# Second attention: softmax results taken later on VectorE, x normalised by ScalarE, another order of exponentials and evictions on ScalarE

## The edit

- `norm`, which writes the normalised x (`xn`), moves from VectorE to ScalarE. There it is an activation with the scale rstd and the bias `centre` = -mean * rstd; VectorE makes `centre` once for all 16 batches, when all four groups of rstd are there. Before, the first `norm` needed only the first of the four groups.
- On ScalarE the exponentials of batch b+1 stand later in the step: the first one behind the evictions of x transposed and of the first half of the queries, the others one place later each, and the fourth one in the next step, behind its first eviction of transposed probabilities.
- On VectorE `finish` and `row_stats` of batch b-1 stand later: `finish` behind the third group's `find_low` and the second group's `invert`, `row_stats` at the end of the step.

```diff
@@ start of the second attention
+        centre = t.sb("centre", [128, B])
...
+        centre_ready = t.sem("centre_ready")
@@ ScalarE
+            def norm(b, q):
+                if not early(b, 2):
+                    act.wait_ge(xnT_made, b - 1)
+                at = slice(b, b + 1) if isinstance(b, int) else bass.ds(b, 1)
+                nc.scalar.activation(xn[q][:, :], k.x[:, b, :], ACT.Identity, bias=centre[:, at],
+                                     scale=k.rstd[:, at]).then_inc(xn_ready, 1)
+
             def step(i, par):
                 b, q = 2 * i + par, par
                 before, ahead, following = runs(b, -1), runs(b, 2), runs(b, 1)
+                if ahead:
+                    norm(b + 2, q)
                 take_pT(b, 0)
-                if following:
-                    exponentials(b + 1, 1 - q, 0)
+                if not early(b, 1):
+                    exponentials(b, q, 3)
                 if before:
                     take_o(b - 1, 1 - q, 1)
                 if ahead:
...
                 if ahead:
                     take_q(b + 2, q, 0)
                 if following:
+                    exponentials(b + 1, 1 - q, 0)
+                take_pT(b, 2)
+                if following:
                     exponentials(b + 1, 1 - q, 1)
-                take_pT(b, 2)
                 if ahead:
                     take_q(b + 2, q, 1)
-                if following:
-                    exponentials(b + 1, 1 - q, 2)
                 take_o(b, q, 0)
                 take_pT(b, 3)
                 if following:
-                    exponentials(b + 1, 1 - q, 3)
-
+                    exponentials(b + 1, 1 - q, 2)
+
+            act.wait_ge(centre_ready, 1)
+            for b in range(2):
+                norm(b, b)
             for b in range(2):
                 take_xnT(b, b, t_ps if b else in_ps)
@@ VectorE
-            def norm(b, q):
-                if not early(b, 2):
-                    dve.wait_ge(xnT_made, b - 1)
-                at = slice(b, b + 1) if isinstance(b, int) else bass.ds(b, 1)
-                nc.vector.tensor_scalar(xn[q][:, :], k.x[:, b, :], k.mean[:, at], k.rstd[:, at],
-                                        ALU.subtract, ALU.mult).then_inc(xn_ready, 1)
-
...
             def step(i, par):
                 b, q = 2 * i + par, par
-                before, ahead, following = runs(b, -1), runs(b, 2), runs(b, 1)
-                if ahead:
-                    norm(b + 2, q)
+                before, following = runs(b, -1), runs(b, 1)
                 if following:
                     find_low(b + 1, 1 - q, 0)
                 invert(b, q, U - 1)
                 if following:
                     find_low(b + 1, 1 - q, 1)
                     invert(b + 1, 1 - q, 0)
+                    find_low(b + 1, 1 - q, 2)
+                    invert(b + 1, 1 - q, 1)
                 if before:
                     finish(b - 1)
                 if following:
-                    find_low(b + 1, 1 - q, 2)
-                    invert(b + 1, 1 - q, 1)
+                    find_low(b + 1, 1 - q, 3)
+                    invert(b + 1, 1 - q, 2)
                 if before:
                     row_stats(b - 1)
-                if following:
-                    find_low(b + 1, 1 - q, 3)
-                    invert(b + 1, 1 - q, 2)
 
             norm_stats(nc, dve, k, norm_own, var_ready)
-            dve.wait_ge(rstd_ready, 1)
-            for b in range(2):
-                norm(b, b)
             dve.wait_ge(rstd_ready, GROUPS)
+            nc.vector.scalar_tensor_tensor(out=centre[:, :], in0=k.mean[:, :], scalar=-1.0, in1=k.rstd[:, :],
+                                           op0=ALU.mult, op1=ALU.mult).then_inc(centre_ready, 1)
             for g in range(U):
                 find_low(0, 0, g)
```

## The program it belongs to

```python
x = x + tanh(g_xattn[0]) * L0_xattn(layernorm(x), ctx)
x = x + tanh(g_ffn[0])   * L0_ffn(layernorm(x))
x = x + tanh(g_xattn[1]) * L1_xattn(layernorm(x), ctx)     # here
x = x + tanh(g_ffn[1])   * L1_ffn(layernorm(x))

def L1_xattn(q, k, v):
    qh, kh, vh = split(q @ Wq), split(k @ Wk), split(v @ Wv)   # 16 heads of 64
    dots = where(mask | causal, -max, qh @ kh.T / 8)
    return merge(softmax(dots) @ vh) @ Wo + bo
```

## Where the time went without the edit

| | before |
|---|---|
| median of three runs | 684.76 us (681.29 to 684.81) |
| the profiled execution | 680.43 us, span 678.6 us |
| busy over the span: TensorE, VectorE, ScalarE, GpSimd | 81%, 54%, 53%, 52% |
| second attention | from about 349 us to 567 us of the span |

### Its profile

One profiled execution on the slowest core, in us unless ns is written; L12 is line 12 of the kernel. 1 busy time (PEld: TensorE's weight loads), 2 busy tenths in 40 slices (PEclk: granted clock), 3 DMA queues, 4 the chain that ended last, 5 costly groups with the idle time before them and its releaser, 6 DMA issues. The chain is left out here.

```text
span 678.6 us, 15117 instructions
## 1 busy us (share of the span) xinstructions
PE 549.3 (81%) x4514; PEld 440.0 (65%) x4515; DVE 368.1 (54%) x941; ACT 357.8 (53%) x1122; POOL 356.0 (52%) x361
## 2 busy tenths in 40 slices
PE   1799999997999899999854988988988875403996
PEld 1466666655677689999543877766766764403995
DVE  4378888785442024442225687776776764520553
ACT  1799999982625633443523655555545543211663
POOL 3676666663077425445237676566666662072444
PEclk9999999997899979999977899999999987555998
DMA  3011111193215822221900336336223130023231
GB/s 93 4 56 56 54 54 54 54 297 109 93 40 208 336 93 71 71 66 49 351 21 31 110 110 199 129 111 199 78 66 119 62 118 9 0 88 100 75 96 39
DMA packets 36364, 67.35 MB, mean 99 GB/s; under 512 B 7520, under 2 KB 22880, under 8 KB 34112
## 3 DMA queue, kind: packets, MB, share of 16 engines
q1 hardware_dynamic: 30528, 43.81, 20.7%
q10 hardware_dynamic: 2016, 14.68, 5.4%
q0 software_dynamic: 3776, 8.31, 3.5%
HBM read 43.80 MB, written 28.60 MB: 107 GB/s over the span
## 5 line engine op out<-in xcount | busy, mean ns | idle before, releaser
L841 POOL TENSOR_TENSOR att_probs<-att_probs,att_low 128x512 f32<-128x512 f32 x64 | 66.5, 1040 | 65.3 <-DVE att_low L885 63.9
L439 POOL TENSOR_TENSOR att_probs<-att_probs,att_inv 128x512 f32<-128x512 f32 x64 | 66.5, 1040 | 47.3 <-DVE att_inv L502 47.3
L380 ACT ACTIVATE att_probs<-att_sc_ps,att_low 128x128 f32<-128x128 f32 x256 | 89.9, 379 | 1.7 <-DVE att_low L482 1.2
L1329 POOL DMA_INDIRECT slots<-ffn_rowbuf,ffn_slot x48 | 48.7, 1014 | 55.4 <-ACT ffn_rowbuf L1263 21.2
L1195 PE MATMUL ffn_bank<-ffn_xt,ffn_upw 128*128 128x128 f32 x496 | 71.8, 291 | 2.0 <-ACT ffn_xt L1278 1.5
L779 ACT ACTIVATE att_probs<-att_probs 128x512 f32<-128x512 f32 x64 | 40.1, 628 | 59.9 <-POOL att_probs L841 59.9
L259 PE MATMUL att_sc_ps<-att_kT,att_qT 128*128 128x512 f32 x128 | 71.3, 645 | 0.2 <-issue 0.2
L846 POOL TENSOR_TENSOR att_probs<-att_probs,att_inv 128x512 f32<-128x512 f32 x64 | 66.5, 1040 | 4.7 <-DVE att_inv L891 4.7
L1195 PEld LDWEIGHTS ffn_bank<-ffn_xt,ffn_upw 128*128 128x128 f32 x496 | 64.2, 202 | 5.7 <-ACT ffn_xt L1278 2.8
L1205 PE MATMUL ffn_bank<-kept_wdn,ffn_hT 128*128 x496 | 66.2, 277 | 0.4
L1278 ACT ACTIVATE ffn_xt<-ffn_bank 128x128 f32<-128x128 f32 x62 | 17.2, 278 | 91.0 <-PE ffn_bank L1183 89.9
(11 more groups left out here) (177 smaller groups left out, 1145.7 us busy)
## 6 DMA issues: line engine op xcount, KB each, us to landing
kv<-ffn_stage ACTq DMA_DIRECT2D x14, 1024.0 KB, 4.8
kept_kT<-kv SPq DMA_DIRECT2D x14, 512.0 KB, 5.5
kept_v<-kv SPq DMA_DIRECT2D x14, 512.0 KB, 4.2
kept_wup<-in_up SPq DMA_DIRECT2D x16, 256.0 KB, 3.8
kept_wdn<-in_down SPq DMA_DIRECT2D x16, 256.0 KB, 4.6
ffn_xin<-slots SPq DMA_DIRECT2D x23, 128.5 KB, 2.2
ffn_xin<-slots SPq DMA_DIRECT2D x39, 65.0 KB, 2.0
slots<-in_padding SPq DMA_DIRECT2D x8, 260.0 KB, 3.8
```

The source lines that it names most:

```text
L380: last = nc.scalar.activation(p[:, hh, :], src[:, hh, :], ACT.Exp, bias=low[U * q + g][:, hh:hh + 1], scale=-1.0, accum_out=total[U * q + ...
L439: nc.gpsimd.tensor_tensor(p, p, wide(inv[U * q + g][:, :], S), ALU.mult).then_inc(probs_ready, 1)
L841: nc.gpsimd.tensor_tensor(p, p, wide(low[U * q + g][:, :], S), ALU.subtract).then_inc(shifted, 1)
L1329: nc.gpsimd.indirect_dma_start(slots_dram.rearrange("t s c -> (t s) c"), bass.IndirectOffsetOnAxis(slot[p][:, b:b + 1], 0), rowbuf[p][:, b ...
```

## On the chip

New time over old: 0.9606, so faster.

The changed kernel takes 656.04 us (median of four runs, 654.04 to 658.03) against 684.46 us for the kernel before: a ratio of 0.9606, 95% interval 0.9571 to 0.9641, 28 us faster. The forecast was 667 us with a range from 659 to 677; the direction was right and the size too small.

What follows compares the result with a forecast made beforehand. A loop of waits through all engines was taken to set the step. Steps saving 19 us, 3.5 lost at the start and about 2.5 given back summed to -18 us: 667 us expected, range 659 to 677.

Steps and rivals of the forecast that it cites:

- a loop of waits, not the work of an engine, set the step: Second attention's steps: no engine is full; two steps take 25.4 us, TensorE busy 21.29, so waits set the step.
- the change cuts this loop twice: VectorE does one find_low and one invert before asking for the projection; ScalarE evicts x transposed without the exponential ahead.
- the step after was put at 11.1 us: Full steps: 11.1 instead of 12.7 us, 1.6 saved, over about 12 full steps 19 us.
- TensorE's own list: TensorE in two steps: with its 3.9 us of waits all gone, 21.5 us would be left.
- 0.3 us of wait a step for x transposed: TensorE keeps about 0.3 us a step, as ScalarE has norm, two evictions and an exponential around x transposed's place.
- the phase's start and end: Start: some 3.5 us lost as centre needs all four rstd groups, about 2.5 back in first steps; no end term.
- norm's move: VectorE loses norm and ScalarE has room for it; no separate size was given for the relief.
- The strongest way to the other side: Later exponentials delay inverses; VectorE and GpSimd form a loop as long as the old, ending at 688 us; slower 0.03.

## Afterwards

### Why the prediction was right in its direction and too small

**The main cause.** Before, ScalarE took the first exponential of the next batch ahead of the eviction of x transposed, and that exponential closed a loop around all engines that was longer than any engine's work. The change puts it behind. With ScalarE's new order of the four exponentials alone, VectorE's order and norm left as they were, the kernel took 656.12 us against 684.22 beside it, as little as with the full change (656.04). The four moved together; that the first one's place is what counts is read from the traces, and no run moved it by itself. With VectorE's new order alone it stayed ahead, TensorE went on waiting 0.92 us a step for x transposed, and the kernel took 664.27 us. The loop in the trace before, one step from finish to finish:

```profile
450.56 0.35 DVE L897 SCALAR_TENSOR_TENSOR kept_x<-att_y_ps,kept_tg,kept_base 128x128 f32 x1 [2.68 <-PE att_y_ps L716]
...
455.45 0.35 DVE L872 TENSOR_SCALAR att_xn<-kept_x,kept_mean,kept_rstd 128x128 f32 x1
...
455.75 0.69 DVE L882 SCALAR_TENSOR_TENSOR att_probs<-att_sc_ps,kept_bias 128x512 f32<-128x512 f32 x1
...
457.25 1.04 POOL L841 TENSOR_TENSOR att_probs<-att_probs,att_low 128x512 f32<-128x512 f32 x1 [0.55 <-DVE att_low L885]
...
458.06 0.66 PE L696 MATMUL att_t_ps<-kept_ident,att_probs 128*128 128x128 f32 x4
...
458.32 0.63 ACT L779 ACTIVATE att_probs<-att_probs 128x512 f32<-128x512 f32 x1 [1.47 <-POOL att_probs L841]
...
459.33 0.27 ACT L768 ACTIVATE att_xnT<-att_in_ps 128x128 f32<-128x128 f32 x1
...
459.65 1.16 PE L673 MATMUL att_in_ps<-att_xnT,kept_wq 128*128 128x128 f32 x8 [0.94 <-ACT att_xnT L768]
...
460.65 1.95 PE L716 MATMUL att_y_ps<-kept_wo,att_oT 128*128 128x128 f32 x16
...
462.78 0.35 DVE L897 SCALAR_TENSOR_TENSOR kept_x<-att_y_ps,kept_tg,kept_base 128x128 f32 x1 [2.67 <-PE att_y_ps L716]
```

Read it downward: VectorE finishes one batch at 450.56, works without a pause through its list up to the next first minimum, GpSimd shifts at 457.25, ScalarE takes the exponential at 458.32, and only behind it x transposed at 459.33; TensorE makes the queries at 459.65, the projection at 460.65, and VectorE can finish the next batch at 462.78, 12.22 us after the last. Norm, on VectorE, stands on this loop too: in the next step it took 0.94 us behind 0.45 us of issue instead of 0.35, and that step took 13.16 us. The same part of a step in the changed kernel:

```profile
438.11 0.33 PE L666 MATMUL att_in_ps<-kept_ident,att_xn 128*128 128x128 f32 x1
...
438.80 0.27 ACT L770 ACTIVATE att_xnT<-att_in_ps 128x128 f32<-128x128 f32 x1
...
439.46 0.66 PE L698 MATMUL att_t_ps<-kept_ident,att_probs 128*128 128x128 f32 x4
...
439.96 1.06 PE L675 MATMUL att_in_ps<-att_xnT,kept_wq 128*128 128x128 f32 x8
...
440.85 1.95 PE L718 MATMUL att_y_ps<-kept_wo,att_oT 128*128 128x128 f32 x16
...
441.62 0.62 ACT L781 ACTIVATE att_probs<-att_probs 128x512 f32<-128x512 f32 x1
```

x transposed is evicted by 439.07, 0.9 us before TensorE comes to the queries, and the exponential follows when TensorE is already at the projection.

**Right: a loop of waits, not the work of an engine, set the step.** With 16 matmuls a step added, the kernel before was 684.70 us against 682.92 beside it, a ratio of 1.0023 (0.9996 to 1.0049), and its twelve full steps took 150.76 us against 150.79 without them. The changed kernel with the same addition grew from 656.04 to 665.70 us, its twelve steps from 127.06 to 136.00 us. Work on TensorE was free in the old loop and is paid for now.

**Half right: "the change cuts this loop twice".** The prediction named both cuts, VectorE's finish behind more of its own work and ScalarE's x transposed ahead of the exponential, and gave them equal standing. They are not equal. VectorE's order alone gives 664.27 us, some 20 of the 28 us (steps of 11.45 us, TensorE still waiting for x transposed); ScalarE's order alone gives all. With the changed kernel put back to VectorE's old order the time was 655.39 us (ratio 0.9564, 0.9512 to 0.9616, against 0.9606, 0.9571 to 0.9641): no gain of the later finish shows once the exponentials stand later. The 2.7 us in front of finish, VectorE's longest wait, were a place where the loop showed, not the place that had to be changed.

**Wrong: the step after was put at 11.1 us, and it is 10.59.** This is the largest missed term: over twelve steps I forecast a gain of 19 us, and the traces give 150.79 - 127.06 = 23.7 us. Two terms of the sum failed: two steps of TensorE's list are 0.98 us shorter than I put them, and the wait that I left it is not there. Against them stand 0.33 us a step of waits, in the steps that load weights, that I had not counted.
First, TensorE's own list was sized as its busy time and small gaps, 21.5 us for two steps, by taking its waits (3.9 us) off the 25.4. The list takes 20.52 us, the length of two undisturbed steps in which TensorE does not wait. A line of the profile's waits counts from the modelled end of the matmul before, but matmuls that follow each other overlap. From the transposes of the probabilities to the queries, start to start, it was 1.59 us before (458.06 to 459.65) and is 0.50 after (439.46 to 439.96): 1.09 us were lost there, and the profile's line says 0.94. Over two steps 25.38 - 20.52 = 4.86 us were lost where the profile's waits show 3.9. The Trainium skill, in "Perfetto Trace Analysis" under "Identifying the Most-Contended Engine", says that the busy share of matmuls is no good measure of the distance to the limit, because they are pipelined, and to take the matmul work as a share of the peak (MFU) and the busy share of the weight loads instead. The traces agree in this: for the same work the weight loads are steady, 18.28 us of two steps before and 18.20 after (72% and 89%), while the matmuls' busy time reads 21.29 and 20.52 us. They also show that the share of the weight loads was 89% and not 100% where TensorE no longer waited.
Second, I left TensorE 0.3 us of wait a step for x transposed. None is left; in undisturbed steps TensorE is busy for all of 20.52 us. What keeps the mean at 10.59 and not 10.26 lies in the steps that load the next experts' weights, where TensorE at times waits for the keys' transfer (up to 0.6 us). That this is due to the weights was not tried.

**Wrong: the phase's start and end.** I reckoned 1 us lost at the start (3.5 lost to centre, 2.5 given back) and nothing at the end. The start gains 1.1 us: 3.1 are lost up to the last eviction of the first queries, and 4.2 come back by the second step. X transposed, no longer behind GpSimd's sums, is evicted 9.6 us after that last eviction of queries, where it was 15.4 us before. But the clock differs too: it was granted at 0.50 (1.2 GHz) from 364.2 to 377.9 us before, and from 369.0 to 375.8 us after, so that the first half of the next queries took 2.07 us before and 1.06 after. How the 4.2 us divide is not shown.

The end, from the last eviction of queries to the next phase, took 27.48 us before and takes 23.96 after: 3.5 us gained where I had put nothing, because I had counted full steps only. It is another chain than the loop above, as the last two steps have no x transposed and no queries: before, VectorE waited 1.49 us for the projection ahead of its last minima, and TensorE later stood 2.56 us in front of evicted probabilities. With VectorE's new order alone the end took 23.47 us, with ScalarE's alone 24.2. About 1.2 of the 3.5 us are the clock, by estimate. In the trace before, the granted clock fell from 1.00 to 0.50 for 3.4 us, shortly after TensorE had stood for these 2.56 us; in the trace after it stayed at 1.00. The same piece of TensorE's list, first in the kernel before, then in the kernel before with the 16 added matmuls, whose clock did not fall there (stretch, length; busy us of TensorE, its weight loads, VectorE, ScalarE, GpSimd; clock; DMA):

```profile
554.21:559.67 5.46, 5.46 (x40) 4.92 (x41) 1.04 (x3) 2.31 (x4) 2.55 (x3) 0.69 0.01 3
```

```profile
557.70:561.93 4.23, 4.07 (x40) 3.55 (x41) 1.04 (x3) 2.31 (x4) 2.55 (x3) 1.00 0.01 5
```

Together 23.7 + 1.1 + 3.5 = 28.3 us instead of 18.

**Incomplete: norm's move, told as a relief with room to spare.** With norm back on VectorE and both new orders kept, the kernel took 658.33 us. There norm closes the next loop: it stands behind the third inverse and the row statistics, it is slow in every step (1.19 us, and 0.83 us behind 0.32 us of issue, in turn), TensorE waits up to 1.0 us for it, and the step is 11.33 us where the full change has 10.26. The move gives shorter steps and costs about 3 us at the start, where centre needs all of rstd. That is why ScalarE's order alone, without the move, also shows the whole gain: its steps are longer (10.47 and about 11.5 in turn, twelve of them 130.57 us against 127.06) and its start is 2.0 us shorter than with the full change. In sum the two effects of the move nearly cancel, within what the intervals can tell. No run moved norm alone.

**The strongest way to the other side did not come.** I feared a new loop through the later inverses. VectorE does now wait for exponentials (3.0 us in 25.4) and GpSimd for inverses (2.6 us), but off the path: the undisturbed step is TensorE's, which is busy for all of it.

### What to carry to other kernels

Where no engine is full, follow one step from an instruction back to itself in the next step, and look on that loop for an instruction that stands on it only because it comes first in its engine's list; moving it, here with the three that follow it, can be worth all of a larger reordering (656.12 us against 656.04). The longest wait on the loop tells that there is one, not what to move: the later finish, at VectorE's 2.7 us, brought nothing that the exponentials' order did not bring. To size what TensorE's list will take when its waits are gone, measure from start to start of matmuls without a wait between them, not its busy time: 20.52 us against 21.5 for two steps here.

### What the runs showed of the hardware that was not expected

- In the kernel before, the same norm took 0.35 us on VectorE in one step and 0.95 us, after 0.44 us of issue, in the other, the first of each turn of the program's loop. Where the row statistics stood right ahead of it, with VectorE's new order alone, it was slow in both steps (1.00 us, and 0.64 behind 0.33 of issue), and also ahead of the loop, where its address is fixed (1.11 us at 392.60). So neither the loop's turn nor an address from a register explains it by itself, and the cause stays open. On ScalarE it took 0.48 us in every step (478 to 492 ns over 16). The Trainium skill, in "ScalarE: Activation LUTs" under "What ACT_TABLE_LOAD costs", gives 186 ns + 0.833 ns an element and 93 ns for each operand that points to a value per partition; as an estimate by that page, 128 elements with scale and bias of this kind come to 479 ns, and the trace agrees.
- Sixteen matmuls that repeat the ones before them into the same place added 0.87 us to a step, although the originals take 1.02 us from their start to that of the next group.
